# A four-layer graph network on one core: the last stage by spans, paired counting, direct first indices

### Which function is being tuned?

```python
h = jnp.maximum(_layernorm(x, axis=-1), 0.0)
# fourth layer: nodes = h
v = (nodes @ Wv + bv).reshape(N, HEADS, HEAD_DIM)
...
seg_max = jax.ops.segment_max(scores, tgt, num_segments=N)
w = jnp.exp(scores - seg_max[tgt])
seg_sum = jax.ops.segment_sum(w, tgt, num_segments=N)
weights = w / seg_sum[tgt]
attended = weights[..., None] * v[tgt]
agg = jax.ops.segment_sum(attended, tgt, num_segments=N).reshape(N, HIDDEN)
out = agg @ Wo + bo
x = nodes + out
mu = jnp.mean(x, axis=-1, keepdims=True)
var = jnp.var(x, axis=-1, keepdims=True)
return (x - mu) / jnp.sqrt(var + 1e-05) * gamma + beta
```

### What does the change do?

1. In counting, one matmul takes a pair of chunks (128 columns of weights by 100 moving columns, of which the two matching halves count) instead of one chunk (64 by 50). The halves are joined by four selecting matmuls instead of two.
2. In `sorted_index`, five small VectorE operations that rank the chunks move from the head to behind the copy of the first indices, and the addition for `cons` moves to the end.
3. In the passes of layers 0 and 2, the first ring of gathers reads its indices straight from the index table; the loop over the rings begins at 1.
4. `last_stage`: one semaphore for the gathers of each span; the shares are formed span by span; the carried total is picked by TensorE; the hidden state is centred into the same PSUM bank to which the projection is added; the variance is taken for all partitions, and its root as exp(-0.5 ln(v)).

```diff
 # sort_edges, counting
-                            for q in range(GC):
-                                last = nc.tensor.matmul(ps[0:LOWS, 0, 0:HIGHS], onehot_low[:, j, q // 2, :, q % 2], onehot_high[:, j, q // 2, :, q % 2],
+                            for q in range(GC // 2):
+                                last = nc.tensor.matmul(ps[:, 0, 0:2 * HIGHS], onehot_low[:, j, q, :, :].rearrange("p l z -> p (l z)"),
+                                                        onehot_high[:, j, q, :, :].rearrange("p h z -> p (h z)"),
                                                         start=False, stop=True, skip_group_check=True)
...
+                for n in range(4):
+                    last = nc.vector.tensor_scalar(pick[:, n, :], k["iota"][:, :], pick_at[:, n:n + 1], None, ALU.is_equal)
...
-                nc.tensor.matmul(ps[:, 7, 0:NB], k["ident"][0:LOWS, :], pair[:, 0, :], start=True, stop=False)
-                nc.tensor.matmul(ps[:, 7, 0:NB], shift[:, :], pair[:, 1, :], start=False, stop=True).then_inc(joined, 1)
+                for n in range(4):
+                    last = nc.tensor.matmul(ps[:, 7, 0:NB], pick[:, n, :], parts[:, n // 2, n % 2, :], start=n == 0, stop=n == 3)
...
 # layer 0 (layer 2 alike)
-            for j in range(RING):
-                sp.dma_start(idx[:, j, :], g["src"][:, j * U:(j + 1) * U]).then_inc(indexed[j], 16)
...
-            with pool.Fori(0, LOOPS) as i:
+            for j in range(RING):
+                for q in range(U):
+                    pool.sem_inc(admitted, 1)
+                    nc.gpsimd.indirect_dma_start(there[:, j, q, :], None, table,
+                                                 bass.IndirectOffsetOnAxis(g["src"][:, j * U + q:j * U + q + 1], 0)).then_inc(gathered[j][q], 16)
+            with pool.Fori(1, LOOPS) as i:
                 for j in range(RING):
-                    pool.wait_ge(indexed[j], i * 16 + 16)
+                    pool.wait_ge(indexed[j], i * 16)
...
 # last_stage, tensor
-            for n in range(SP + 4):
+            pe.wait_ge(carry_step, 3)
+            for n in range(OCTS):
+                nc.tensor.matmul(ps[:, 7, n * P:(n + 1) * P], hot_t[:, n, :], placed_carry[:, :, :].rearrange("p t v -> p (t v)"), start=True, stop=True,
+                                 skip_group_check=True)
...
+            for n in range(SP + 1):
+                if n >= 1:
...
+                    nc.tensor.matmul(ps[:, 6, 0:size], k["mean_of"][:, :], sq[:, s % 2, 0:size], start=True, stop=True, skip_group_check=True).then_inc(var_ready, 1)
                 if n < SP:
...
+                    pe.wait_ge(agg_kept, n + 1)
+                    nc.tensor.matmul(ps[:, bank(n), 0:b - a], wo_c[:, :], agg_t[:, n % 2, 0:b - a], start=False, stop=True, skip_group_check=True).then_inc(projected, 1)
+                if n >= 1:
+                    s = n - 1
                     pe.wait_ge(finished, s + 1)
...
 # last_stage, vector
-            for n in range(2):
-                nc.vector.tensor_tensor(picked[:, n, :].rearrange("p (t h s) -> p t h s", t=NB, h=H),
-                                        run["hot_seg"][:, :, None, :].to_broadcast([P, NB, H, SEGS]),
-                                        ps[:, 7, n * P:(n + 1) * P].rearrange("p (o h s) -> p o h s", o=1, h=H).to_broadcast([P, NB, H, SEGS]), ALU.mult).then_inc(node_step, 1)
-            for n in range(2):
-                dve.wait_ge(node_step, n + 1)
-                nc.vector.tensor_reduce(carried_in[:, n, :, :], picked[:, n, :].rearrange("p (t h s) -> p t h s", t=NB, h=H), AX.X, ALU.add).then_inc(node_step, 1)
...
-            dve.wait_ge(found, 16 * NB)
+            def chain(s):
+                at, many = blocks[s][0], len(blocks[s])
+                t, done = slice(at, at + many), CHAIN * s
+                dve.wait_ge(found[s], 16 * many)
+                nc.vector.tensor_tensor(joint[:, t, :], runs[:, 0, t, 0:H], runs[:, 1, t, 0:H], ALU.max).then_inc(node_step, 1)
...
+            for n in range(SP + 1):
                 if n < SP:
+                    chain(n)
+                if n >= 1:
+                    s = n - 1
                     a, b = SPANS[s]
                     dve.wait_ge(rooted, s + 1)
-                    nc.vector.reciprocal(root[:, s % 2, :], root[:, s % 2, :]).then_inc(inverted, 1)
...
+                    nc.vector.tensor_tensor(y[:, s % 2, 0:b - a], ps[:, bank(s), 0:b - a], root[:, s % 2, 0:b - a], ALU.mult).then_inc(normed, 1)
                     dve.wait_ge(normed, s + 1)
...
 # last_stage, scalar
-                    nc.scalar.activation(root[:, s % 2, :], ps[0:4, s, 0:P], ACT.Sqrt, bias=k["eps"][0:4, 0:1]).then_inc(rooted, 1)
+                    nc.scalar.activation(log[:, s % 2, 0:size], ps[:, 6, 0:size], ACT.Ln, bias=k["eps"][:, 0:1]).then_inc(logged, 1)
...
+                    nc.scalar.activation(root[:, s % 2, 0:size], log[:, s % 2, 0:size], ACT.Exp, scale=-0.5).then_inc(rooted, 1)
```

More of the change, by code:

```diff
@@ L448, in _ @@
                 pe.wait_ge(split, 1)
-                nc.tensor.matmul(ps[0:LOWS, 0, 0:HIGHS], k["zeros"][:, 0:LOWS], k["zeros"][:, 0:HIGHS], start=True, stop=True,
+                nc.tensor.matmul(ps[:, 0, 0:2 * HIGHS], k["zeros"][:, :], k["zeros"][:, 0:2 * HIGHS], start=True, stop=True,
                                  skip_group_check=True)
@@ L471, in sort_edges @@
             reached = s.sb("reached" + tag, [NB, NV])
-            halves = s.sb("halves" + tag, [LOWS, HIGHS])
-            shift = s.sb("shift_half" + tag, [LOWS, P])
+            halves = s.sb("halves" + tag, [P, 2 * HIGHS])
+            pick_at = s.sb("pick_at" + tag, [P, 4])
+            pick = s.sb("pick" + tag, [P, 4, P])
             shifted, halves_kept, joined = s.sem("shift_made" + tag), s.sem("halves_kept" + tag), s.sem("halves_joined" + tag)
@@ L485, in _ @@
             def _(dve):
-                nc.vector.tensor_scalar(shift[:, :], k["iota"][0:LOWS, :], float(LOWS), k["part"][0:LOWS, 0:1], ALU.subtract, ALU.is_equal).then_inc(shifted, 1)
-                nc.vector.tensor_copy(halves[:, :], ps[0:LOWS, 0, 0:HIGHS]).then_inc(halves_kept, 1)
+                nc.vector.tensor_copy(halves[:, :], ps[:, 0, 0:2 * HIGHS]).then_inc(halves_kept, 1)
+                for o in range(2):
+                    for z in range(2):
+                        last = nc.vector.tensor_scalar(pick_at[:, 2 * o + z:2 * o + z + 1], k["part"][:, 0:1], float(2 * LOWS * o - z), 0.5, ALU.add, ALU.mult)
+                last.then_inc(shifted, 1)
+                dve.wait_ge(shifted, 1)
+                for n in range(4):
+                    last = nc.vector.tensor_scalar(pick[:, n, :], k["iota"][:, :], pick_at[:, n:n + 1], None, ALU.is_equal)
+                last.then_inc(shifted, 1)
                 dve.wait_ge(joined, 1)
@@ L516, in _ @@
             def _(pe):
-                pe.wait_ge(shifted, 1)
+                pe.wait_ge(shifted, 2)
                 pe.wait_ge(halves_kept, 1)
-                pair = halves[:, :].rearrange("q (t o) -> q o t", o=2)
-                nc.tensor.matmul(ps[:, 7, 0:NB], k["ident"][0:LOWS, :], pair[:, 0, :], start=True, stop=False)
-                nc.tensor.matmul(ps[:, 7, 0:NB], shift[:, :], pair[:, 1, :], start=False, stop=True).then_inc(joined, 1)
+                parts = halves[:, :].rearrange("q (t o z) -> q o z t", o=2, z=2)
+                for n in range(4):
+                    last = nc.tensor.matmul(ps[:, 7, 0:NB], pick[:, n, :], parts[:, n // 2, n % 2, :], start=n == 0, stop=n == 3)
+                last.then_inc(joined, 1)
                 pe.wait_ge(step, 1)
@@ L739, in sorted_index @@
         blk = turned_src[0:1, :, :].rearrange("o t p -> o (t p)")[:, 0:NV]
-        rank = shared[0:1, 0:NV]
+        rank = turned_sb[0:1, :, :].rearrange("o t p -> o (t p)")[:, 0:NV]
         ranked = c.sem("chunks_ranked")
@@ L783, in _ @@
             nc.vector.tensor_scalar(blk, g["block"][:, :], float(P), None, ALU.mult).then_inc(scaled, 1)
+            dve.wait_ge(kind_in, 16)
+            dve.wait_ge(padded, 1)
+            nc.vector.tensor_scalar(kind_hot, kind[:, :], k["part"][0:T, 0:1], None, ALU.is_equal).then_inc(hotted, 1)
+            for n, (at, to) in enumerate(SPANS):
+                dve.wait_ge(tet_made, n + 1)
+                nc.vector.tensor_copy(tet[:, at:to], wide(ps)[:, at:to]).then_inc(tet_kept, 1)
+            dve.wait_ge(led, 1)
+            nc.vector.tensor_copy(first[:, :], ps[:, 7, NB * H:NB * H + NT]).then_inc(based, 1)
             groups = g["block"][:, :].rearrange("o (n u) -> o n u", u=U)
@@ L795, in _ @@
             dve.wait_ge(ranked, 5)
[L796 to L806, removed]
             dve.wait_ge(loaded, 16)
@@ L2490, in _ @@
             for j in range(RING):
-                sp.wait_ge(indexed[j], 16 * (LOOPS + 1))
+                sp.wait_ge(indexed[j], 16 * LOOPS)
         @block.gpsimd
         def _(pool):
-            with pool.Fori(0, LOOPS) as i:
+            for j in range(RING):
+                pool.sem_inc(admitted, 1)
```

(158 more changed lines are left out.)

100 lines of the change are left out of this document (29 added, 71 removed).

### What did one profiled run look like?

How to read it: one execution, slowest core, us unless ns; L and a number is a source line. 1 busy time by engine, 2 the same in 40 slices (tenths; PEclk the granted TensorE clock), 3 DMA queues, 4 the chain that set the end, 5 groups by cost and what they waited for, 6 DMA issues and landing times. The chain is left out here.

```text
span 6819.4 us, 129521 instructions
## 1 busy us (share of the span) xinstructions
PE 4993.2 (73%) x25701; PEld 3959.9 (58%) x25702; DVE 5111.4 (75%) x17750; ACT 1383.8 (20%) x3721; POOL 4753.7 (70%) x4627
## 2 busy tenths in 40 slices
PE   6777776766666776666679999788888985555555
PEld 5777776445555555555446666468877874444433
DVE  6766666688888788888868888767777765666665
ACT  2222222123332232223322222111010111000001
POOL 1777777477777577777737777647777755777774
PEclk7555555799999999999989999977677666555556
DMA  6555554544444444444424444435555544444442
GB/s 186 129 125 124 122 124 105 163 131 131 131 131 130 111 131 130 131 131 130 129 46 63 63 62 62 79 107 134 129 132 132 131 97 87 92 92 91 91 91 50
DMA packets 919146, 759.39 MB, mean 111 GB/s; under 512 B 585511, under 2 KB 750515, under 8 KB 917011
## 3 DMA queue, kind: packets, MB, share of 16 engines
q0 software_dynamic: 233264, 421.09, 25.6%
q1 hardware_dynamic: 677100, 327.25, 20.0%
q10 hardware_dynamic: 8704, 10.11, 0.4%
HBM read 676.11 MB, written 80.55 MB: 111 GB/s over the span
## 5 line engine op out<-in xcount | busy, mean ns | idle before, releaser
L1320 POOL DMA_INDIRECT there<-table_wide,idx x1664 | 1589.8, 955 | 593.4 <-issue 503.2
L1459 PE MATMUL ps<-here,hot_t 128*128 x3328 | 959.6, 413 | 270.8 <-DVE there L1383 212.6
L2501 POOL DMA_INDIRECT there<-table_wide,idx x832 | 818.4, 984 | 356.7 <-issue 252.1
L3120 POOL DMA_INDIRECT there<-table_narrow,idx x832 | 790.4, 950 | 357.1 <-issue 253.4
L709 POOL DMA_INDIRECT rec<-out_recd,posd x806 | 805.4, 999 | 272.0 <-issue 261.0
L1469 PE MATMUL ps<-relu,hot_s 128*128 128x129 f32 x3328 | 581.2, 299 | 393.2 <-DVE hot_s L1353 392.2
L3277 PE MATMUL ps<-here,hot_t 128*128 x1664 | 514.2, 468 | 465.8 <-DVE prod L3201 456.4
L1459 PEld LDWEIGHTS ps<-here,hot_t 128*128 128x128 f32 x3328 | 589.2, 197 | 433.5 <-issue 380.1
L1469 PEld LDWEIGHTS ps<-relu,hot_s 128*128 128x128 f32 x3328 | 501.6, 200 | 584.1 <-issue 554.8
L2139 POOL DMA_INDIRECT partial_sums<-row_sums1a,idx1a x416 | 697.7, 1677 | 194.1 <-issue 100.0
L1383 DVE TENSOR_TENSOR there<-there,ps 128x512 f32<-128x512 f32 x832 | 566.6, 681 | 279.2 <-DMA there<-table_wide,idx 218.7
(11 more groups left out here) (528 smaller groups left out, 9130.2 us busy)
## 6 DMA issues: line engine op xcount, KB each, us to landing
locrows<-loc_row SPq DMA_DIRECT2D x416, 256.0 KB, 3.6
krowd<-key_row SPq DMA_DIRECT2D x201, 256.0 KB
there<-table_wide,idx POOLq DMA_INDIRECT x2496, 2.9
src_rows1a<-slot_src_row SPq DMA_DIRECT2D x52, 512.0 KB
lrowd<-lo_row SPq DMA_DIRECT2D x201, 128.0 KB
attr_raw<-in_edge_attr SPq DMA_DIRECT2D x201, 128.0 KB
there<-table_narrow,idx POOLq DMA_INDIRECT x832, 2.5
rec<-out_recd,posd POOLq DMA_INDIRECT x806
```

The lines of the kernel that those rows point to most:

```text
L1320: nc.gpsimd.indirect_dma_start(there[:, j, q, :], None, table, bass.IndirectOffsetOnAxis(idx[:, j, q:q + 1], 0)).then_inc(gathered[j][q], 16)
L1459: last = nc.tensor.matmul(ps[:, TARGETS + m % 2, (q % 2) * 2 * F:(q % 2 + 1) * 2 * F], hot_t[:, j % 2, q * P:(q + 1) * P], here[:, :, :].r ...
L2501: nc.gpsimd.indirect_dma_start(there[:, j, q, :], None, table, bass.IndirectOffsetOnAxis(idx[:, j, q:q + 1], 0)).then_inc(gathered[j][q], 16)
L3120: nc.gpsimd.indirect_dma_start(there[:, j, q, :], None, table, bass.IndirectOffsetOnAxis(idx[:, j, q:q + 1], 0)).then_inc(gathered[j][q], 16)
```

### How fast was the old version?

| what | value |
|---|---|
| median of 3 runs | 6807.01 us (6803.24 to 6807.08) |
| the profiled execution's own time | 6821.08 us |
| span of the profiled execution | 6819.4 us |
| mean granted TensorE clock | 0.764 |
| busy: PE, DVE, ACT, POOL | 73%, 75%, 20%, 70% |
| 20 to 120 us (counting): PE busy, DVE busy | 74.97 us, 70.03 us |
| 20 to 120 us: DVE idle until a counting matmul ended | 26.3 us |
| 6731 to 6771 us (last stage, gathers): PE, DVE, POOL busy | 16.36, 24.39, 25.78 us |
| 6771 to 6820 us (last stage, after the gathers): PE, DVE, ACT busy | 34.00, 27.10, 14.47 us |

### What happened to the run time?

Faster: a run takes 0.54% less time than it did.

| what | before | after |
|---|---|---|
| median | 6803.24 us (5 runs, 6798.2 to 6807.08) | 6766.12 us (5 runs, 6759.07 to 6773.44) |
| ratio | | 0.9946, 95% interval 0.9934 to 0.9957 |
| the profiled execution: own time, span | 6821.08, 6819.4 us | 6759.07, 6757.4 us |
| mean granted TensorE clock | 0.764 | 0.768 |

The change makes the kernel 0.54% faster, 37 us by the ratio with an interval of 29 to 45 us. The forecast was 6774 us, 6760 to 6789 us. So a stage of one pair of traces is read beside the same stage of the experiments.

The account below looks back on a forecast made before the run. Gathers paced by GpSimd held the last stage, then the carried total its start. Four terms, last stage 20, index stage 6, edge passes 6, counting 1 us, made 33 us: 6774 us, with 6760 to 6789 us for 8 in 10.

Parts of the forecast that it names:

- the last stage ends 20 us earlier: Last stage: work starting span by span, 11 us for the first span and 6 us each, ends near 6799 us.
- the counting brings 1 us: Counting: pairs halve TensorE's matmuls, but VectorE's 70 of 100 us stay and four selections are added: 1 us.
- the index stage is 6 us shorter: Index stage: five rank operations (4.3 us) leave the head, and copies slip under TensorE's 10.8 us: 6 us.
- direct first indices bring 6 us: Three edge passes paced by GpSimd: gathers that wait for no index copy start 2.2 us sooner in each: 6 us.
- the rival: Last stage and edge passes: 9 us span loop, early starts swallowed, slower count: 6809 us; no chance of its own given.

Follow-up runs that it names:

- the second (6754.6 us, four runs): The changed kernel unaltered, measured again on the same chip as the changed kernel with the old last stage: 6754.6 us, ratio 0.9935 to the kernel before.

### Why was the prediction right in its time, and where a term was not?

**Main cause.** The new last stage forms the shares of a span as soon as that span's gathers have landed. It took 57.8 to 60.0 us in three traces, the old one 82.7 to 88.3 us in four: 26 us less, the larger part of the 37 to 49 us that the whole change brought. Put alone into the kernel before, it brought 28 us; taken out of the changed kernel, it cost 31 us. And it takes the overlap to gain: with one wait for all gathers put in front of the first span, everything else new, the stage took 83.3 us, as long as before, and the kernel 6787.0 us, no less than with the old last stage (6785.9 us). The lighter carried total, the missing reciprocals and the shorter pipeline brought nothing by themselves. With the overlap they can count: VectorE is ready for the first shares 12.9 us into the stage instead of 26, and the end is set by the seven spans that follow (45.1 us), no longer by the last gather. How the 26 us divide between the waits by span and the earlier readiness is not shown, as no run had the one without the other.

**Step: the last stage ends 20 us earlier.** Right in mechanism, 6 us too small. VectorE was to be ready for the first shares 15.3 us into the stage, and was after 12.9 us; each further span was to add 6 us, and it added 5.6 us in the mean of five; the first span was to need 11 us, and it needed 10.3 us to its last VectorE operation. The estimate took a span's projection at 1.6 us, a mean from the trace of the kernel before, where TensorE had stood idle for 25.3 us and was granted a clock of 0.50 (the level of 1.2 GHz) in the first 9 us after the gathers. In the new stage it is never idle that long, the clock was granted at 0.83 to 1.00 from 10 to 50 us into it, and the projection took 1.2 us (7.3 us for six spans). That more of the work would run at the level of 2.4 GHz was not in the sum.

**Step: the counting brings 1 us.** This is the term that failed: it brought about 5 us. It was argued that VectorE's 70 us of work in 100 us stay. That is true (it did not fall), but it bounds nothing: VectorE was idle for 30 us, and 26.3 us of that ended with a counting matmul, as the trace of before shows. The two engines take turns, since TensorE also does node work of up to 5.7 us at a stretch while VectorE can be only two buffers ahead. When TensorE comes back, VectorE waits for the first 16 matmuls, 0.7 us of them at full clock; with pairs it waits for 8, 0.5 us. That is only 0.2 us for each of 10 to 15 waits. Over the whole stage the counting matmuls took 29.0 to 29.8 us of TensorE instead of 38.9 to 39.6 us, so TensorE came to its node work and back earlier. VectorE's wait was 12.5 to 12.9 us in five traces with the pairs, against 20.7, 21.7 and 26.3 us in the three without, and the histogram came at 109.9 to 110.9 us instead of 114.5, 115.9 and 120.4 us: 5 us by the medians. A part of this may go with TensorE's clock and not with the number of matmuls, and the runs do not separate it: from 40 to 100 us the granted clock was 0.86, 0.92 and 0.93 with single chunks and 0.94 to 0.96 with pairs, and the latest histogram is that of the trace with 0.86. Part of the won time is given back at once: TensorE is done at 103.3 us, but the DMA engines are busy until 104.7 us, and the next block starts only at 107.4 us. VectorE idles 5.4 us there instead of 2.3 us. The four selections cost 1.3 us: from the block's first VectorE instruction to `hist` it took 3.4 us instead of 2.1 us.

**Step: the index stage is 6 us shorter.** It was 4 us shorter, 53.9 to 54.3 us in four traces against 58.1 to 58.3 us in the four with the old order. The five rank operations left the head as forecast, but they had covered a load. Once they are gone, VectorE waits 2.4 us for the node kinds to land, so the first product starts 5.0 us into the stage instead of 6.9 us: 1.9 us won there, not 4.3. The copies slipped under TensorE's 10.8 us as forecast.

**Step: direct first indices bring 6 us.** Without a copy of the indices to wait for, the first gather starts 0.4 to 0.8 us into each pass instead of 2.3 to 2.5 us (4.1 us in the second pass of the trace of before). Alone the edit brought 8 us, with an interval of 1 to 14 us, and the passes were 6 us shorter by the medians of the traces. This fits the forecast. The 16.6 us by which the three passes differ between the first two traces is mostly scatter between executions.

**The sum and the rival.** The terms came out as 26 (last stage), 5 (counting), 4 (index stage) and 6 us (direct first indices), 41 in place of 33. The forecast of 6774 us, with a range of 6760 to 6789 us, was too careful by 8 us against the first measure (6766.1 us), inside the range, and by 19 us against the second (6754.6 us, four runs), just below it. The path to the other side, a span's loop of 9 us and early starts swallowed by later waits, with 6809 us, did not come about in either half. Its price was not worked out either: without the gains of the last stage and the edge passes, 6809 us still needed a count some 8 us slower, and the count was faster.

Two statements of the Trainium skill bear on this. The Trainium skill ("TensorE: Matmul & The Clock Gate", Weight-path perf modes) says that the faster weight load needs a full 128-column weight that is not fp32. The traces agree: a bf16 load of 64 columns took 113 ns in the median and one of 128 columns 98 ns, so that a pair's load is no dearer than a single chunk's. The Trainium skill ("Perfetto Trace Analysis", DMA Instruction — SWDGE (GPSIMD)) says that the end that the profile gives for a DMA issued from GpSimd is the end of descriptor generation, not of the transfer. The trace agrees: in the kernel before, the last of the 25 gathers is busy for 0.95 us and its data land 2.65 us after it began.

### What carries over to other kernels?

Where a tail waits for a row of transfers that one queue paces at 1.25 us each, give each group of transfers its own semaphore and let the tail run group by group; then look at what else keeps the consumer from being ready when the first group lands, since that bounds how much overlap can be won. A busy share of 70% is not a bound: read what ended the idle 30%, and if it is one engine taking turns with another, fewer instructions on the other can pay (here about 5 us). Before moving work out of a stage's head, ask which load it was covering.

### What did the runs show that was not expected?

- Counting matmuls: 16 of 64 by 50 columns took 0.69 us at full clock, 8 of 128 by 100 took 0.53 us, and 0.85 us at a granted clock of 0.50. Twice the width cost little for each instruction.
- From 20 to 35 us, the first 15 us of counting, the granted clock was 1.00, 0.59 and 0.51 in three traces with single chunks, and 0.50, 0.50, 0.66, 1.00 and 1.00 in five with the pairs, where the histogram was ready within 1 us of the same time whatever the clock.
- Code that no edit touched moved by up to 12 us between traces: the scatter stage took 1060.4 to 1072.8 us. One pair of traces can mislead about any stage that issues hundreds of indirect DMAs.
